# Output projections and the next batch's norm, each moved by a step or two in a software pipeline of attention heads

### What does this kernel compute?

```python
x = x + attention(layernorm(x), ctx, ctx, mask, Wq, Wk, Wv, Wo, 16)
x = x + experts(layernorm(x), ...)          # 16 experts, top 4, and a shared one

def attention(q, k, v, attn_mask, Wq, Wk, Wv, Wo, num_heads):
    qh, kh, vh = proj_heads(q, Wq), proj_heads(k, Wk), proj_heads(v, Wv)
    scores = jnp.einsum('bhqd,bhkd->bhqk', qh, kh) + attn_mask
    probs = jax.nn.softmax(scores, axis=-1)
    ctx = jnp.einsum('bhqk,bhkd->bhqd', probs, vh)
    ctx = ctx.transpose(0, 2, 1, 3).reshape(b, s, -1)
    return jnp.einsum('bse,de->bsd', ctx, Wo)
```

### What does the change do?

The four output projections of a batch are done in steps 15, 17, 23 and 25 (H is 16) instead of 14, 16, 22 and 24. The two halves of the next batch's norm are done in steps 8 and 9 instead of 6 and 8, and its transposes in step 10 instead of 9. The store of a batch's rows and the load of x two batches on follow the last output projection, by `h == WO_STEPS[-1] - H`, and so move from step 8 to step 9.

```diff
-    BN_STEPS, AG_STEP, XN_STEPS, XT_STEP = (0, 2), 4, (6, 8), 9
+    BN_STEPS, AG_STEP, XN_STEPS, XT_STEP = (0, 2), 4, (8, 9), 10
 
     V_STEPS = (12 - H, 13 - H, 4, 5)
 
-    WO_STEPS = (14, H, H + 6, H + 8)
+    WO_STEPS = (15, H + 1, H + 7, H + 9)
```

### What did one profiled run look like?

How to read it: one execution, slowest core, us unless ns; L and a number is a source line. 1 busy time by engine, 2 the same in 40 slices (tenths; PEclk the granted TensorE clock), 3 DMA queues, 4 the chain that set the end, 5 groups by cost and what they waited for, 6 DMA issues and landing times.

```text
span 2105.8 us, 57683 instructions
## 1 busy us (share of the span) xinstructions
PE 2014.3 (96%) x16164; PEld 1950.7 (93%) x16164; DVE 1856.6 (88%) x6148; ACT 1673.1 (79%) x4763; POOL 1527.1 (73%) x2552
## 2 busy tenths in 40 slices
PE   7999999999999999999999999999988999999994
PEld 6999999999999999999999999998978999999994
DVE  7999999989898999999998989899988678877766
ACT  6999898888888888888888888888876666565662
POOL 4565678887878787888878787878765666655536
PEclk9999999999999999999999999999999999999997
DMA  7777787777777877766566666565667899888876
GB/s 207 194 185 183 190 212 210 200 201 214 206 208 200 208 208 210 206 175 161 157 166 164 166 163 166 158 163 160 164 183 233 293 318 313 305 286 282 294 242 205
DMA packets 252736, 439.99 MB, mean 209 GB/s; under 512 B 35600, under 2 KB 145680, under 8 KB 252432
## 3 DMA queue, kind: packets, MB, share of 16 engines
q1 hardware_dynamic: 227856, 369.17, 62.3%
q0 software_dynamic: 24576, 67.14, 9.7%
HBM read 133.40 MB, written 135.00 MB: 127 GB/s over the span
## 4 chain that ended last, share of the span: by engine, by line
PE 54%; DVE 19%; POOL 17%; issue 6%; ACT 2%; DMA 1%; SPq 0%; POOLq 0%; DVEq 0%; ACTq 0%
PE pj L115 6%; PE pj L117 6%; PE pj L116 6%; PE pT L990 5%; POOL E L878 5%; DVE E L1231 5%; PE pV L1003 5%; PE epG L115 4%; PE epG L117 4%; PE epG L116 4%; PE epT L1743 3%; DVE PT_lo L1250 3%; POOL sorted_rows L857 3%; PE pS L979 2%; PE pS L980 2%
## 5 line engine op out<-in xcount | busy, mean ns | idle before, releaser
L878 POOL TENSOR_SCALAR E<-E,rinv 128x256 f32<-128x256 f32 x1024 | 481.8, 481 | 274.2 <-DVE rinv L1206 267.3
L1071 ACT ACTIVATE E<-E,negmax 128x256 f32<-128x256 f32 x1024 | 508.7, 502 | 1.6 <-DVE negmax L1231 1.6
L1231 DVE CUSTOM_DVE_ANT_0 E<-pS,m_in 128x256 f32<-128x256 f32 x1024 | 386.4, 414 | 19.2 <-PE pS L980 18.0
L1706 POOL DMA_INDIRECT block<-expert_rows,slot x256 | 245.2, 958 | 169.7 <-PE epY L117 126.5
L1250 DVE TENSOR_TENSOR PT_lo<-pT,PT_hi 128x512 fp32r<-128x512 f32 x512 | 350.0, 684 | 20.6 <-ACT PT_hi L1089 17.2
L1089 ACT ACTIVATE PT_hi<-pT 128x512 fp32r<-128x512 f32 x512 | 304.6, 595 | 12.3 <-PE pT L990 4.9
L990 PE MATMUL pT<-ident,E 128*128 128x128 f32 x2048 | 307.6, 272 | 4.2 <-POOL E L878 3.3
L1003 PE MATMUL pV<-PT_hi,V 128*128 128x256 f32 x1024 | 285.2, 300 | 6.9 <-DVE PT_lo L1250 6.7
L979 PE MATMUL pS<-qk_st 128*128 128x256 f32 x1024 | 270.3, 286 | 12.5 <-DMA qk_st<-qk_sp 12.5
L980 PE MATMUL pS<-qk_st,qk_sp 128*128 128x256 f32 x1024 | 267.0, 282 | 0.0
L1003 PE MATMUL pV<-PT_lo,V 128*128 128x256 f32 x1024 | 265.7, 281 | 0.0
(11 more groups left out here) (318 smaller groups left out, 6797.4 us busy)
## 6 DMA issues: line engine op xcount, KB each, us to landing
qk_st<-qk_sp SPq DMA_DIRECT2D x512, 192.0 KB, 3.2
qk_st<-qk_sp SPq DMA_DIRECT2D x512, 128.0 KB, 3.2
sorted_rows<-qk_st SPq DMA_DIRECT2D x144, 256.0 KB
xg<-sorted_rows SPq DMA_DIRECT2D x72, 512.0 KB, 5.4
expert_rows<-block SPq DMA_DIRECT2D x72, 512.0 KB
x_in<-in_x SPq DMA_DIRECT2D x32, 256.0 KB, 3.3
c_in<-in_ctxT SPq DMA_DIRECT2D x32, 256.0 KB, 3.8
m_in<-in_mask SPq DMA_DIRECT2D x32, 256.0 KB, 4.2
```

What stands on the lines that cost most here:

```text
L878: last = pool.tensor_scalar(e[:, t, :], e[:, t, :], rinv[:, r, t:t + 1], 1.0, ALU.mult, ALU.mult)
L1071: last = act.activation(E[r][:, t, :], E[r][:, t, :], ACT.Exp, bias=negmax[:, r, t:t + 1], scale=-1.0, accum_out=rowsum[:, r, t:t + 1])
L1231: last = dve.tensor_tensor_reduce(out=E[r][:, t, :], in0=pS[g % 2][:, t, :], in1=m_in.tile(b)[:, t, :], scale=-1.0, scalar=BIG, op0=ALU.ad ...
L1706: pool.indirect_dma_start(out=cbuf[n % NCB][:, j, :], out_offset=None, in_=expert_rows[g][0:units_filled(s) * S, :], in_offset=bass.Indire ...
```

### What were the times without the change?

| | before |
|---|---|
| median of 3 runs | 2108.14 us |
| profiled execution, its time | 2107.65 us |
| its span in the profile | 2105.8 us |
| TensorE busy | 2014.3 us (96%) |
| VectorE busy | 1856.6 us (88%) |
| ScalarE busy | 1673.1 us (79%) |
| GpSimd busy | 1527.1 us (73%) |

### What was expected?

With TensorE busy 97% and VectorE 93% in the attention part, only waits could go, not work. 2108 - 3 (waits removed) + 1 (VectorE and banks) = 2106 us, within 2091 to 2121 us 8 times in 10.

### What happened to the run time?

About level: a run takes 0.22% more time than it did.

| | before | after |
|---|---|---|
| median | 2108.59 us (2106.42 to 2110.93, 15 runs) | 2113.35 us (2111.85 to 2114.96, 15 runs) |
| ratio to before | | 1.0022, 95% interval 1.0014 to 1.0030 |
| profiled execution, its time | 2107.65 us | 2115.5 us |
| its span | 2105.8 us | 2113.7 us |

The kernel is 4.8 us slower.

A forecast was written before the change was run, and what follows sets the result against it.

The forecast's parts named there:

- One step more ends the wait for the low half of the attention output and that for 1/std: Attention part, every second batch: one step (about 3 us) ends TensorE's 9.1 us and VectorE's 10.2 us of waits over 1,100 us.
- Most of the 13 us that these waits are worth is given back: Attention part: TensorE reaches the transposes behind GpSimd's scaling of E earlier and waits there; 3 us of about 13 us counted.
- 1 us set against VectorE's work and the banks: Steps 7 to 10: VectorE's work moves later, steps 7 and 10 put three results through two projection banks; 1 us added.
- The sums of work over steps 6 to 11 stay as they were: Steps 6 to 11: VectorE's work moves between steps, but its sum over them was claimed to be unchanged.
- The way to the other side: Steps 7 and 10: late-freed bank stalls TensorE about 0.5 us in most batches, kernel 2120 us; slower by over 0.2%: 0.31.

### Why was the prediction wrong?

The kernel before took 2108.59 us, the changed one 2113.35 us; I had forecast 2106 us, a small gain. The main cause of the outcome is that the next batch's transposes now stand in step 10, which in every second batch, from batch 4 to 30, also holds the router's ranks (called even batches here). TensorE then waits for VectorE's splits before it can use one of the two projection banks, 8.8 us in a stretch of 1,100 us where it had waited about 3 us at this place before, and even batches take 48.23 instead of 47.78 us. With only these transposes put into step 11, all else of the change left as it is, the kernel took 2104.72 us, 8.6 us less and 3.4 to 3.9 us less than before.

Point by point:

- **One step more ends the wait for the low half of the attention output and that for 1/std: right.** TensorE's wait for the low half (9.1 us in that stretch) and VectorE's for the next batch's 1/std (10.2 us) are gone.
- **Most of the 13 us that these waits are worth is given back, because GpSimd is late as a whole, and 3 us are left: right that it is given back, and the 3 us came near by luck.** TensorE's wait for GpSimd's scaling of E rose from 2.8 to 18.3 us, more than the 9.1 us that were saved, so nothing was left of these waits; steps 5 to 7 of an odd batch take 0.65 us more than before. I had expected the new wait at the scaling after the one where it came. The gain of the odd batches, 0.22 us each and 2.6 us over the twelve from 5 to 27, came from what I had not counted: steps 3 and 4 take 0.51 us less, where the scores had waited for the DMA that stacks q and k (5.0 us in the stretch), and steps 8 to 11 take 0.36 us less.
- **1 us set against VectorE's work and the banks: this is the step that failed, a term of the sum too small.** I had named steps 7 and 10, each with three results over two banks. Step 7 costs nothing: it takes 4.00 us in even batches, and a plain step (2.09), one projection (1.44, from 3.53 less 2.09) and the logits (0.48, from 2.57 less 2.09) make 4.01. Step 10 has three results only in even batches, and there it is dear: an even batch takes 0.45 us more net, 6.2 us over the 14 of them. With the norm and transposes moved alone, where nothing offsets it, the loss is 0.75 us (0.20 us of it a wait for the norm's second half) and the kernel takes 2118.68 us. What sets the two steps apart is how long TensorE's own products last: between its row maxima of steps 7 and 8 VectorE works 3.73 us against TensorE's 4.00 us, between those of steps 10 and 11 it works 3.29 us against some 2.75 us (2.09, the transposes' 0.44 and the ranks' 0.22), and it enters both steps about 1.5 us behind. This is read from the trace; no run tested it.
- **The sums of work over steps 6 to 11 stay as they were: true, and no measure of the cost.** The same work with the transposes one step on, just ahead of the value projections of steps 12 and 13 in which VectorE catches up, took 8.6 us less. With the transposes in step 11 VectorE is 1.92 us behind TensorE at the start of that step, in the changed kernel 1.38 us. How far behind it may fall is not the whole account: with the ranks put ahead of the transposes in step 10 it was 1.85 us behind there, and the kernel still took 2118.15 us.
- **The way to the other side** that I named, a stall of about 0.5 us for a bank in steps 7 and 10, is what happened, in step 10 and in every second batch; with it in most batches I had put the time at 2120 us.
- **The ends** I had not looked at: outside batches 4 to 27 the profile shows 2.8 us more up to the experts' first transposes, 1.6 us of it in steps 10 to 12 of batch 29, where VectorE works out a table once (12.33 us instead of 10.26, less 0.44 for the transposes that moved in). With the transposes in step 11 these steps still took 12.20 us, so this part does not hang on step 10; no run took it apart.

### What carries over to other kernels?

In a software pipeline whose engines are nearly always busy (97% and 93% for the two busiest here), the sum of work in a stretch does not price a move: the same transposes one step on were worth 8.6 us. Count for each filling of a ring of buffers which earlier one it waits for and what the reader must do before it, and compare the reader's work in that step with the writer's. When two moves are made together, price each against the other's new place: here the projections alone cost 18 us and the norm alone 10 us, both together 5 us, and with one constant set by one more they saved 3.4 us.

### What did the runs show that I had not expected?

- Taking TensorE's wait away made VectorE's worse. With the output projections moved alone, VectorE's wait for 1/std grew from 10.2 to 27.2 us in 1,100 us, the batches in which GpSimd is late took 50.26 instead of 49.13 us, and the kernel 2126.19 us.
- Small products can hold up as much as large ones: the five products of the ranks, of about 0.2 us each, take a turn of the bank ring, and moved from step 10 of the changed kernel to step 11 they made step 12 0.60 us longer (4.10 us against 3.50).
- An engine's program order carries a stall on. With the ranks put ahead of the transposes, ScalarE's high part of the attention output came late behind that of the transposes, and GpSimd waited 9.6 us for it in 1,100 us, where the changed kernel lists no such wait.
